# Bias rows of a recommendation model by one broadcast transfer, and a new order of the first tile's preparation

## The edit

The row with the four biases is no longer loaded into one partition: a transfer with a stride of zero fills all 128 partitions of `bc`. The four matmuls with ones, the copies out of PSUM and their semaphores are gone. In the first tile the dense products stand among the transposes and grams, in a new order. The splits of the layer 3 weights move from ahead of the first tile's layers into its layers 1 and 2. The lists that place the transposes and grams of the following tiles have new numbers.

```diff
-GRAMS_1 = [{7: 0}, {5: 0}, {5: 0}, {}]
-GRAMS_2 = [{14: 1, 42: 2}, {10: 1, 40: 2}, {8: 1, 34: 2}, {}]
-GRAMS_3 = [{16: 3}, {12: 3}, {8: 3}, {}]
-PAIRS_AT = [PRODUCTS_3, PRODUCTS_3, 22, None]
+GRAMS_1 = [{}, {5: 0}, {6: 0}, {}]
+GRAMS_2 = [{2: 0, 26: 1}, {14: 1, 44: 2}, {16: 1, 46: 2}, {}]
+GRAMS_3 = [{6: 2, 23: 3}, {18: 3}, {22: 3}, {}]
+PAIRS_AT = [PRODUCTS_3, PRODUCTS_3, PRODUCTS_3, None]
...
-            sp.wait_ge(w1_in[2], 16)
-            sp.dma_start(bias_row[:], rows_in).then_inc(rows_sem, 16)
             sp.wait_ge(gathered[0][NG - 1], 16 * GROUP_BLOCKS[NG - 1])
+            sp.dma_start(bc[:], bass.AP(tensor=rows_in.tensor, offset=rows_in.offset, ap=[[0, P], [1, N_ROWS]])).then_inc(rows_sem, 16)
...
             for m in range(2):
                 dense_products(m)
+            transpose_features(0, 2)
             grams(0, 0)
-            for m in range(2, 4):
-                dense_products(m)
-            transpose_features(0, 2)
-            for m in range(4, M1):
-                dense_products(m)
             transpose_features(0, 3)
+            dense_products(2)
             grams(0, 1)
             transpose_features(0, 4)
+            for m in range(3, 5):
+                dense_products(m)
             transpose_features(0, 5)
+            dense_products(5)
             grams(0, 2)
+            dense_products(6)
             transpose_features(0, 6)
-            for c in range(4):
-                bias_rows(c)
             transpose_features(0, 7)
             grams(0, 3)
+            dense_products(7)
             transpose_pairs(0)
             for c in range(PAIR_CHUNKS):
                 pe.wait_ge(w1_in[c], 16)
-            pe.wait_ge(pre_out, M1)
-            pe.wait_ge(bc_made, 4)
... (VectorE, first tile)
-            for n in range(5):
+            for n in range(3):
                 split_lo(n)
             features(0, 1)
-            for n in range(5, 7):
-                split_lo(n)
             features(0, 3)
+            split_lo(3)
             features(0, 5)
-            split_lo(7)
-            for c in range(4):
-                bias_rows_out(c)
+            split_lo(4)
+            split_lo(5)
             features(0, 7)
             turn_sums(0)
-            for n in range(M1, SPLIT_LOADS):
-                split_lo(n)
-            ve.wait_ge(bc_made, 4)
+            split_lo(6)
+            split_lo(7)
```

More of the change, by code:

```diff
@@ L49 @@
 PRODUCTS_2, PRODUCTS_3 = 6 * M1, 3 * M2
-FEATURES_1 = [{1: [0], 4: [1]}, {0: [0], 2: [1]}, {0: [0], 1: [1]}, {}]
-FEATURES_2 = [{0: [2], 8: [3], 22: [4], 36: [5]}, {0: [2], 4: [3], 20: [4], 32: [5]}, {0: [2], 2: [3], 14: [4], 26: [5], 44: [6]}, {}]
-FEATURES_3 = [{2: [6], 10: [7]}, {0: [6], 6: [7]}, {2: [7]}, {}]
-GRAMS_1 = [{7: 0}, {5: 0}, {5: 0}, {}]
-GRAMS_2 = [{14: 1, 42: 2}, {10: 1, 40: 2}, {8: 1, 34: 2}, {}]
-GRAMS_3 = [{16: 3}, {12: 3}, {8: 3}, {}]
-PAIRS_AT = [PRODUCTS_3, PRODUCTS_3, 22, None]
+FEATURES_1 = [{2: [0], 6: [1]}, {0: [0], 2: [1]}, {0: [0], 2: [1]}, {}]
+FEATURES_2 = [{6: [2], 18: [3], 36: [4]}, {0: [2], 8: [3], 22: [4], 38: [5]}, {2: [2], 10: [3], 26: [4], 40: [5]}, {}]
+FEATURES_3 = [{0: [5], 14: [6], 20: [7]}, {2: [6], 12: [7]}, {8: [6], 16: [7]}, {}]
+GRAMS_1 = [{}, {5: 0}, {6: 0}, {}]
+GRAMS_2 = [{2: 0, 26: 1}, {14: 1, 44: 2}, {16: 1, 46: 2}, {}]
+GRAMS_3 = [{6: 2, 23: 3}, {18: 3}, {22: 3}, {}]
+PAIRS_AT = [PRODUCTS_3, PRODUCTS_3, PRODUCTS_3, None]
 TURN_3_AT, LAYER_4_AT = 1, 4
@@ L142, in build @@
             idx_neg = sb("idx_neg", [P, TILES * BLOCKS], I32, where=start)
-            bias_row = sb("bias_row", [1, N_ROWS], where=start)
-            ones = sb("ones", [1, P], where=start)
             base = sb("base", [P, TILES * BLOCKS], I32, where=start)
@@ L170, in build @@
         rows_sem = sem("rows_sem")
-        row_ready = sem("row_ready")
-        bc_made = sem("bc_made")
         w_in = [sem(f"w_in{n}") for n in range(SPLIT_LOADS)]
@@ L281, in _ @@
                 sp.dma_start(w1[0:PC, c, :], wt1[c * PC:(c + 1) * PC, :]).then_inc(w1_in[c], 16)
-            sp.wait_ge(w1_in[2], 16)
-            sp.dma_start(bias_row[:], rows_in).then_inc(rows_sem, 16)
             sp.wait_ge(gathered[0][NG - 1], 16 * GROUP_BLOCKS[NG - 1])
+            sp.dma_start(bc[:], bass.AP(tensor=rows_in.tensor, offset=rows_in.offset, ap=[[0, P], [1, N_ROWS]])).then_inc(rows_sem, 16)
             for n in range(M1, SPLIT_LOADS):
-                if n > M1:
-                    sp.wait_ge(w_in[n - 1], 16)
+                if n == M1 + 1:
+                    sp.wait_ge(rows_sem, 16)
+                elif n > M1 + 1:
+                    sp.wait_ge(w_in[n - 2], 16)
                 load_to_split(n)
@@ L376, in grams @@
                     last.then_inc(gram_ready, 1)
[L378 to L385, removed]
             def transpose_pairs(t):
@@ L586, in _ @@
             split_hi(2)
-            split_hi(3)
             bottom_out(5)
-            split_hi(4)
             bottom_out(6)
@@ L592, in _ @@
             features(0, 0)
-            for m in range(4):
+            for m in range(2):
                 dense_products_out(m)
             features(0, 2)
[L596 to L599, removed]
+            dense_products_out(2)
+            split_hi(3)
             features(0, 4)
+            dense_products_out(3)
+            dense_products_out(4)
+            split_hi(4)
+            dense_products_out(5)
+            dense_products_out(6)
+            split_hi(5)
+            features(0, 6)
+            split_hi(6)
+            dense_products_out(7)
+            pairs_out(0)
             split_hi(7)
-            features(0, 6)
-            pairs_out(0)
-            for n in range(M1, SPLIT_LOADS):
-                split_hi(n)
             for t in range(TILES - 1):
@@ L615, in _ @@
                         layer_1_hi(t, 0)
+                if t == 0:
+                    split_hi(8)
                 layer_1_hi(t, 1)
+                if t == 0:
+                    split_hi(9)
+                    split_hi(10)
                 for n in range(PRODUCTS_2):
@@ L622, in _ @@
                         layer_2_hi(t, 0)
+                        if t == 0:
+                            split_hi(11)
                 for n in range(PRODUCTS_3):
@@ L660, in _ @@
             ve.memset(logits[:], 0.0).then_inc(zeroed, 1)
-            ve.memset(ones[:], 1.0).then_inc(zeroed, 1)
             def split_lo(n):
@@ L674, in features @@
                     ve.tensor_copy(zt_features(g // 2, 16, 24), transposed(g, 0, 8)).then_inc(zt_dve, 1)
-            def bias_rows_out(c):
-                ve.wait_ge(row_ready, c + 1)
-                ve.tensor_copy(bc[:, c * 512:(c + 1) * 512], tp[:, c % 2, :]).then_inc(bc_made, 1)
             def turn_sums(t):
@@ L747, in _ @@
                         last_layers(t - 1)
+                if t == 0:
+                    split_lo(8)
                 layer_1_sum(t, 1)
                 layer_1_lo(t, 1)
+                if t == 0:
+                    split_lo(9)
+                    split_lo(10)
+                    ve.wait_ge(rows_sem, 16)
                 for n in range(PRODUCTS_2):
@@ L757, in _ @@
                         layer_2_lo(t, 0)
+                        if t == 0:
+                            split_lo(11)
                 layer_2_sum(t, 1)
```

## The program it belongs to

```
fm = emb_table[arange(26), cat_idx]                   # 512 x 26 x 128, gathered rows
h = relu(dense_x @ Wd1 + bd1)                         # 13 -> 512
h = relu(h @ Wd2 + bd2)                               # 512 -> 256
dense = relu(h @ Wdf + bdf)                           # 256 -> 128
Z = concat([fm, dense], axis=1)                       # 512 x 27 x 128
S = einsum('bie,bje->bij', Z, Z)                      # one 27 x 27 gram for each sample
x = concat([S above its diagonal, dense], axis=-1)    # 351 + 128
x = relu(x @ Wt1 + bt1)                               # layer 1, -> 1024
x = relu(x @ Wt2 + bt2)                               # layer 2, -> 1024
x = relu(x @ Wt3 + bt3)                               # layer 3, -> 512
x = relu(x @ Wt4 + bt4)                               # layer 4, -> 256
return sigmoid(x @ Wo + bo)
```

## The kernel as it stood

| what | value |
| --- | --- |
| median of three runs | 272.01 us |
| the profiled execution's own time | 268.91 us |
| its span in the profile | 267.1 us |
| mean granted clock of TensorE | 0.815 of full speed |
| TensorE matmul (PE), busy | 193.5 us, 72% |
| TensorE weight load (PEld), busy | 140.6 us, 53% |
| VectorE (DVE), busy | 63.6 us, 24% |
| ScalarE (ACT), busy | 49.5 us, 19% |
| GpSimd (POOL), busy | 105.3 us, 39% |

### One profiled run, no edit

One profiled execution on the slowest core, in us unless ns is written; L12 is line 12 of the kernel. 1 busy time (PEld: TensorE's weight loads), 2 busy tenths in 40 slices (PEclk: granted clock), 3 DMA queues, 4 the chain that ended last, 5 costly groups with the idle time before them and its releaser, 6 DMA issues.

```text
span 267.1 us, 3923 instructions
## 1 busy us (share of the span) xinstructions
PE 193.5 (72%) x1753; PEld 140.6 (53%) x1753; DVE 63.6 (24%) x117; ACT 49.5 (19%) x79; POOL 105.3 (39%) x111
## 2 busy tenths in 40 slices
PE   4997243000744948795949597858999999999994
PEld 2343121000322327684738385836788878788872
DVE  3153000000041336420302124110243422533222
ACT  3456000000551008110101031000013211120001
POOL 4787777772557541864543427170000000000000
PEclk9999655555597555977976869786999999999999
DMA  4988554661111110121111101020000000000000
GB/s 138 346 234 254 130 174 153 212 201 35 29 29 52 39 39 2 41 45 46 31 42 20 42 10 49 12 49 12 10 2 0 2 2 2 0 2 0 0 2 0
DMA packets 7797, 16.64 MB, mean 62 GB/s; under 512 B 2278, under 2 KB 3562, under 8 KB 7779
## 3 DMA queue, kind: packets, MB, share of 16 engines
q1 hardware_dynamic: 4452, 9.56, 11.0%
q0 software_dynamic: 3328, 6.82, 10.1%
HBM read 16.37 MB, written 0.00 MB: 61 GB/s over the span
## 4 chain that ended last, share of the span: by engine, by line
PE 66%; another core or an unknown queue 16%; issue 10%; ACT 4%; DVE 2%; DMA 1%; SPq 0%; DVEq 0%
PE mp L445 19%; PE tp L409 10%; PE mp L468 9%; PE gp L374 7%; PE gp L364 5%; PE mp L331 3%; PE mp L480 3%; PE mp L323 3%; PE tp L385 3%; ACT pre L544 1%; PE mp L345 1%; PE tp L422 1%; ACT w2h L535 1%; PE gp L396 1%
## 5 line engine op out<-in xcount | busy, mean ns | idle before, releaser
L310 POOL DMA_INDIRECT rows<-in_emb,row_of x104 | 104.4, 1004 | 81.5 <-PE gp L364 43.7
L374 PE MATMUL gp<-zt 128*32 128x27 f32 x1024 | 23.4, 201 | 36.9 <-issue 32.8
L374 PEld LDWEIGHTS gp<-zt 128*32 128x32 f32 x1024 | 17.3, 114 | 45.6 <-issue 45.2
L409 PE MATMUL tp<-xt,w 117*128 117x128 f32 x192 | 28.3, 305 | 1.0 <-ACT xt L560 0.7
L445 PE MATMUL mp<-w2h,a1h 128*128 128x512 f32 x64 | 28.2, 440 | 0.0
L445 PE MATMUL mp<-w2h,a1l 128*128 128x512 f32 x64 | 28.1, 439 | 0.0
L445 PE MATMUL mp<-w2l,a1h 128*128 128x512 f32 x64 | 27.8, 434 | 0.0
L409 PEld LDWEIGHTS tp<-xt,w 117*128 117x128 f32 x192 | 26.3, 217 | 2.4 <-issue 1.2
L345 PE MATMUL mp<-dense_t,w1d 128*128 128x512 f32 x16 | 11.6, 863 | 21.5 <-ACT pre L544 20.8
L666 DVE TENSOR_TENSOR w2l<-w,w2h 128x1024 fp32r<-128x1024 f32 x8 | 9.7, 1224 | 64.4 <-ACT w2h L535 53.0
L364 PE MATMUL gp<-ident,rows 128*128 128x128 f32 x104 | 20.1, 310 | 5.4 <-issue 5.4
(11 more groups left out here) (72 smaller groups left out, 175.9 us busy)
## 6 DMA issues: line engine op xcount, KB each, us to landing
w<-in_wt SPq DMA_DIRECT2D x13, 512.0 KB
rows<-in_emb,row_of POOLq DMA_INDIRECT x104
w<-in_wt SPq DMA_DIRECT2D x3, 468.0 KB
wd_sb<-in_wd SPq DMA_DIRECT2D x1, 512.0 KB
w1d<-in_wt SPq DMA_DIRECT2D x1, 512.0 KB
wdf_sb<-in_wdf SPq DMA_DIRECT2D x1, 128.0 KB
idx<-in_cat_idx SPq DMA_DIRECT2D x1, 52.0 KB, 1.9
a<-in_wd SPq DMA_DIRECT2D x1, 26.0 KB
```

The costliest lines, as they stand in the source:

```text
L310: pool.indirect_dma_start(out=rows[:, n % RING, :], out_offset=None, in_=emb.rearrange("c v e -> (c v) e"), in_offset=bass.IndirectOffsetO ...
L374: last = pe.matmul(gp[SQ * q:SQ * (q + 1), g // 16, c:c + NZ], zt[:, g, q, :], zt[:, g, q, 0:NZ], start=True, stop=True)
L409: last = pe.matmul(tp[:, m // 4, (m % 4) * P:(m % 4 + 1) * P], w1[0:PC, k, m * P:(m + 1) * P], xt[0:PC, k, :], start=(k == 0), stop=(k == ...
```

## Timing with the edit

Run time went up by 2.8%.

The changed kernel takes 276.9 us (median of ten runs, 274.55 to 278.54) against 272.19 us for the kernel before, measured beside it (267.6 to 276.12). The ratio is 1.028, with a 95% interval of 1.0196 to 1.0366. Ratios compare only runs that are not in the chip's slower state, so they can differ from those of the medians, here 1.017. The kernel became slower, where 262 us had been forecast; whether by more than 2% is not settled, since the interval begins just under 1.02. The two profiled executions lie further apart than the medians: 278.12 us, against 268.91 us before.

What follows compares the result with a forecast made beforehand. TensorE was taken to bound the kernel from about 103 us, waits before that. 7 + 3 + 2 - 4 = 8 us less gives 264 us from 272; a chance of a shorter long wait made it 262 us, range 240 to 270.

Steps and rivals of the forecast that it cites:

- 12 us of gains: First tile's preparation, 68 to 103 us: 7 us for bias matmuls, 3 us for a VectorE copy, 2 us for dense products.
- 4 us of cost: End of layer 3, over three tiles: sums' turn, pair copies and pair transposes no longer covered by products, 4 us more.
- gains could be summed between 68 and 103 us: First tile's preparation: behind the long wait, ending at 67.89 us, savings on the chain could be added up.
- the four bias matmuls' 7.12 us: First tile's preparation: the bias matmuls hold the chain for 7.12 us and fall away; 7 us counted.
- The 3 us for a VectorE copy: Grams behind the second pair of transposes wait 3.37 us for a copy behind weight splits; moved ahead, 3 us less.
- the 2 us for the dense products: First tile's preparation from 68.61 us: dense products fill other waits; two of the last four hold 3.80 us; 2 us less.
- an unexplained wait of 42.74 us: Ahead of ScalarE's third emptying of a dense product, ending at 67.89 us, releaser unnamed; in the likeliest case it stays.
- That the wait might lengthen for one more set of grams: Strongest slower case: one more set of grams ahead of the unexplained wait; 10 us more would give 274 us.
- the late last sets would cost 4 us: Last grams of a tile close to layer 3's end leave turn, pair copies and transposes uncovered: 4 us over three tiles.
- That the new order is worth its gain: First tile's preparation: bias matmuls gone, copy moved ahead, dense products filling waits, counted at 7 + 3 + 2 us.

## Looking back

### Why the prediction was wrong

The main cause of the slower time is the new lists, which place the following tiles' transposes and grams (the small products of one sample's rows, 32 to a set, recorded as 64 matmuls) among the products of the layers. With the old lists put back and all else of the change kept, the kernel took 269.1 us (0.990 of before) instead of 276.9 us: 7.8 us less. In the profiled executions 6.4 us of the loss lie in the first tile's layers, where four sets of grams of the second tile last 23.0 us with the new lists and 17.0 us with the old. They last so long because gathers run under them. Each group of transposes frees ring buffers and GpSimd fills these at once; in the changed kernel the four sets began in such bursts and ended 1.5 to 2 us behind them. The new lists put the last set 3 products behind the last transposes. With the gathers kept out of that stage, each set took 0.76 us and the stage was as long with the new lists (34.15 us) as with the old ones (34.81 us).

The greater part of the error is another one: the gains that did not come. The sum of the prediction counted 12 us of gains and 4 us of cost, for 264 us. Without the lists the change is worth about 3 us (1.0%) instead of 12 us, and the lists cost 7.8 us instead of 4 us. Four steps have to be judged.

- *That gains could be summed between 68 and 103 us on the chain of waits, and that the four bias matmuls' 7.12 us would come off.* This step failed. With the bias rows broadcast and nothing else changed, the kernel took 272.0 us against 271.0 us. The preparation of the first tile ends when VectorE gets the result of its last grams. That was 1.3 to 1.7 us behind the end of the 64th gather, at about 97 us, in the kernel before, with the broadcast alone and in the changed kernel. The bias matmuls lay last on the chain, but the gathers ran at the same time and ended as late without them. That these gathers hold the end is read from the times; no run tested it by itself. The 3 us for a VectorE copy and the 2 us for the dense products brought nothing either: layer 1 began at 103.03 us instead of 102.52 us. The wait for the copy moved from the second set of grams, 3.37 us, to the fourth, 3.11 us.
- *That an unexplained wait of 42.74 us, ahead of ScalarE's third emptying of a dense product, would stay.* It stayed, and the runs show what it is in the changed kernel: the first set of grams, crawling under the gathers. When the second tile's gathers were held back, the crawl ended at 41.5 us instead of 73 us, and the next sets took 1.1 and 0.75 us beside running weight loads; when the weight loads were held back, the crawl went on. *That the wait might lengthen for one more set of grams* named the right direction for a wrong reason. No set was added ahead of it. The third and fourth groups of transposes were; the third now stands ahead of the grams and frees four more buffers. GpSimd therefore stops at 65.9 us instead of 62.1 us, and the crawl ends at 73 us, where the wait had ended at 68 us. It did not decide the time, as the rest of the preparation became shorter by as much.
- *That the late last sets would cost 4 us, by the turn of the sums that no products cover.* This term had no row behind it. The bare turn is real in the third tile, where no gather runs any more: 33.9 us instead of 31.9 us, and 34.0 us with only the last sets late. The fourth tile lost another 1.6 us, as TensorE's clock fell in the changed kernel; with only the last sets late it did not fall. What the sum left out is the larger part, the 6.4 us under the gathers. With only the last sets late and the transposes early, the kernel took 267.05 us, 0.979 of before, so that lateness by itself is not what made the change slow.
- *That the new order is worth its gain.* All of the change without the lists is worth 1.0% (0.3 to 1.7%), not the 12 us (7 + 3 + 2) that were counted for it.

Three things stay open: why gathers in progress hold up TensorE's short instructions, which no run here took apart; why the clock fell behind the bare turn in some kernels and not in another; and which of the new lists' places in the second tile's stage bring back about 1 us (45.9 us against 46.9 us).

### What to carry to other kernels

Where a queue of gathers refills a ring, look at what each transposing step sets off: put many short matmuls as far behind the step that frees buffers as the burst is long, and fill the burst with long matmuls. In the changed kernel, products of 512 columns came 0.23 us apart between 120.5 and 124.7 us, with gathers running, while the set of grams that began at 125.0 us took 4.3 us. A chain of waits shows what came last, not what would end last without it; before counting a piece of it as a gain, ask what else ends at the same moment (here, by the times, the 64th gather). And a wait that the profile calls "remote" or "issue" and that lasts 43 of 267 us is worth an answer before any sum is made around it.

### What the runs showed of the hardware

Gathers in progress stretch TensorE's issue of short matmuls. A set of grams (64 recorded matmuls) took 0.75 us with no gather running and 1.5 to 7.1 us beside gathers in the first tile's layers. In the changed kernel the first set took 49 us under an unbroken run of gathers, with pauses of up to 2.6 us between single matmuls. The pauses went on for 7 us behind the last gather's end (65.9 us), the last ones at 0.5 us. It isn't a matter of grams alone: with the second tile's gathers held back into layer 1, its matmuls of 128 columns waited 14 us for issue.

The record of a TensorE instruction does not show when its result reaches the engine that waits for it. In the kernel before, the record of the third dense product ends at 39.1 us, and ScalarE, which waits for it, started at 67.86 us; with the broadcast alone the record of the last grams ends at 93.43 us and VectorE started at 99.14 us. The Trainium skill, in "Perfetto Trace Analysis", under "Tensor Engine Instruction", says that the end that is reported there is computed from the instruction's size, and that the semaphore follows once PSUM has taken the data. The trace agrees that the semaphore comes behind the recorded end, here by 6 to 29 us.

The slow sets also cost clock. In the changed kernel TensorE was busy for 2.05 us of the 6.3 us of the third set in the first tile's layers (138.7 to 145.0 us). In the 4.5 us that followed, the granted clock was 0.50, the lower of its two levels (1.2 of 2.4 GHz), and the products of 512 columns came 0.43 us apart instead of 0.23 us. With the gathers kept out of that stage, TensorE's busy time apart from the grams fell from 35.0 to 29.1 us. By this estimate some 6 of the 25.6 us by which the stage became shorter belong to the clock. With the old lists this busy time was 35.5 us, so the clock does not explain the difference between the lists there.

A short pause can cost more than itself, but need not. In the changed kernel, TensorE was busy for 1.41 of 3.1 us while the sums of the fourth tile were turned; the granted clock was 1.00 there and 0.56 in the 2.7 us that followed. The first 12 matmuls of layer 1 then took 2.67 us instead of 1.60 us in the third tile:

```profile
239.40:242.50 3.10, 1.41 (x5) 0.61 (x5) 2.59 (x4) 0.98 (x2) 0.00 (x0) 1.00 0.00 0
242.50:245.20 2.70, 2.67 (x13) 2.67 (x14) 0.00 (x0) 0.00 (x0) 0.00 (x0) 0.56 0.03 6
```

(Columns: window, its length, busy time of TensorE matmul, weight load, VectorE, ScalarE and GpSimd, granted clock, DMA share, GB/s.) Before the change products stood in that place and the clock stayed at 1.00. With only the last sets late, TensorE was again busy for 1.41 of 3.1 us there, and the clock stayed at 1.00 in the 2.7 us that followed, where those 12 matmuls took 1.60 us. So the pause alone does not decide it.
